# Weight loads of the later stages issued from GpSimd instead of SyncE in a two-layer transformer kernel

## The chip, the cores and the metric

The kernel runs on 8 cores of one Trainium2 chip. Each core takes two of the sixteen sequences and needs nothing from the others. The metric is the device time of the slowest core, in microseconds (us).

## The reference

The input is `x` of 16 x 512 x 128 in float32. Two layers follow, each an attention part and a mixture of experts:

```python
# layer 0, attention with a relative bias
xn = layernorm(x); q, k, v = heads(xn @ Wq.T) / sqrt(8), heads(xn @ Wk.T), heads(xn @ Wv.T)
x = x + (softmax(causal(q @ k.T + rel[:, clip(i - j, 0, 128)])) @ v) @ Wo.T      # 16 heads of 8
# layer 0, latent attention with rotary positions, then one of 4 experts of width 512
x = x + latent_attention(rmsnorm(x))
x = x + one_expert(rmsnorm(x))             # argmax of x @ gate_w.T; W1, relu, W2
# layer 1, attention without a mask, q scaled by a learned metric
x = x + metric_attention(x)                # the metric: tanh(tanh(v @ W1.T + b1) @ W2.T + b2)
# layer 1, 32 experts of width 64, the best 8 of the best 4 groups, and a shared expert
x = x + routed_experts(x) + shared_expert(x)
```

The kernel holds the order of the sums and the projections, but computes both kinds of layer 0's attention from the same normalised input where the algebra lets it, with queries and keys split into three bfloat16 parts that are stacked.

## The kernel before

**Stages.** For each of its two sequences (b = 0, 1; 512 tokens) a core runs a chain of small steps (normalise, project, split, route, the mixtures) and three attentions, each in two halves of 8 heads. A half is called a unit, u = 0 to 5; attention 0 has the relative bias, attention 1 is the latent one, attention 2 has no mask. For a unit TensorE makes the scores a first time and VectorE takes their row maxima (items `mx`, lines 570, 584 and 1124), the negated maxima are turned (item `mrow`, L694), copied by ScalarE to `bf16_rows` (L926) and loaded by SyncE as two more rows under the queries (L474). Then the scores are made again transposed (items `st`, L597), with the bias added by VectorE for attention 0 (L1141), ScalarE takes exp (L939), GpSimd masks the latent attention's tiles (L1440), TensorE multiplies with the values (`pv`, L623) and turns the result (`fin`, L710).

**Order.** All steps of both sequences stand in one list, `ORDER`, written out by hand as a string of turns (`TURNS`). Every engine walks this same list and does its own share of each item, so each engine is in order; semaphores tie them together. GpSimd's queue is part of this: what it issues at an item stands before its work for every later item.

**Stacks and scratch.** The split parts of q and k are written to a scratch tensor in HBM by SyncE (`store_parts`, L439) and read back in another layout (`load_stack`, L453), four DMAs of 192 KB in rows of 512 bfloat16 each, that is 1,024 bytes. `q1hi` and `k1hi` are the items that split the latent attention's q and k. At `("k1hi", 1)` SyncE stores three parts of k, waits for all of the sequence's stores of this attention (`scr_w`) and loads the stacks of sequence 1's unit 1. The first item that needs them is `("mx", 1, 1, 3, (0,))`, 23 places further down the list, where TensorE waits on `stk1`.

**The 11 loads.** Right behind these stack loads, in the same branch, SyncE issues the loads of the first mixture's weights (`MOE0`: `gate0`, `only`, `b2row`, `up0`, `down0`) and of all of layer 1's (`LAYER1_WEIGHTS`: `W2`, `router`, `shared`, `gw1`, `uw1`, `dw1`) through `load` (L413). Five of them are 1,024 KB each (rows of 8 KB to each of 128 partitions), the whole is 5,972 KB. TensorE waits for `moe0_in` first at item `gate0`, and for `layer1_in` later. The next thing SyncE has to do behind them is the load of the maxima of sequence 1's unit 0, at `("mrow", 1, 0)`.

**GpSimd around there.** At `k1hi` GpSimd subtracts twice (L1400, L1402); the second gives the last part of k, for which the last store waits. Its next item is `v1`, an addition to the residual (`xt += xn`, L1406), which is needed first at layer 0's second output projection. After that it has nothing until the masking of the first tiles of the latent attention (L1440). VectorE, at the end of a unit's maxima, writes them as two bfloat16 parts (`nmp`): a cast (L1132) and a subtraction of two small tiles of SBUF (L1133).

No DMA of the kernel before is issued by GpSimd; two come from ScalarE (the loads of x) and all the others from SyncE.

Of the kernel before, what the change touches and what calls it, by code (L numbers as in the profile page):

```python
# [17 lines left out]
CORES, BATCHES = 8, 2  # L18
# [251 lines left out]
def layers_kernel(nc, x, out, w0, w1, w1k, w2, m0_up, m0_down, m0_b2, m0_gate, m1_gate_w, m1_up_w, m1_down_w,  # L270
# [5 lines left out]
    with ctx:  # L276
        def sb(name, shape, dt=F32):
# [46 lines left out]
        sem = {n: ctx.enter_context(nc.semaphore(n)) for n in SHARED_EVENTS}  # L324
# [11 lines left out]
        MOE0 = [(gate0, m0_gate), (only, one_expert), (b2row, m0_b2), (up0, m0_up), (down0, m0_down)]  # L336
        LAYER1_WEIGHTS = [(W2, w2), (router, m1_router), (shared, m1_shared), (gw1, m1_gate_w), (uw1, m1_up_w),
                          (dw1, m1_down_w)]
# [4 lines left out]
        def staging(a, b, n):  # L343

            if a == 0 and ("qk0", b) in STAGED_IN_PROBS:
                return staged_in_probs[:, 3 * n:3 * n + 3]
            return (q3, k3)[n][:]
# [12 lines left out]
        def freed(engine, *keys):  # L360

            for slot in range(PAIRS + 1):
                uses = [PLACES[key][1] + 1 for key in keys if PLACES[key][0] == slot]
                if uses:
                    engine.wait_ge(sem[f"free{slot}"], 2 * max(uses))
# [43 lines left out]
        @block.sync  # L409
        def _(sp):  # L410
            def load(pairs, name):
                for t, d in pairs:
                    sp.dma_start(t[:], d).then_inc(sem[name], 16)  # L413

            def load_bias(half):
                heads = slice(half * H // 2, (half + 1) * H // 2)
                sp.dma_start(biasT[:, heads], rel_t[:, heads]).then_inc(sem[f"rel{half}_in"], 16)

            load([(ident, eye)], "ident_in")
            load(CONST, "const_in")  # L420
            load([(W0, w0)], "w0_in")
            load_bias(0)
            load([(W1, w1), (W1k, w1k)], "w1_in")
            sp.dma_start(cosT, rope_cos).then_inc(sem["rope_in"], 16)
            sp.dma_start(sinT, rope_sin).then_inc(sem["rope_in"], 16)
            load_bias(1)
            for m in mem:
                for i in range(2):
                    k0 = 64 * i + ROWS
                    sp.dma_start(m.kst[k0:k0 + MAX_PARTS].rearrange("p s n t -> p (s n t)"), ones)\  # L430
                        .then_inc(sem["ones"], 16)

            def store_parts(b, a, n, parts):

                for part in parts:
                    places = [place for place, stored in enumerate(BLOCKS[n]) if stored == part]
                    apart = places[1] - places[0] if places[1:] else 1
                    src = staging(a, b, n)[:, part, :].unsqueeze(1).broadcast_to((128, len(places), T))
                    sp.dma_start(scr[b, a, n, :, places[0]:places[-1] + 1:apart], src).then_inc(ev[b]["scr_w"], 16)  # L439

            def store_both(b, a, events):
                for n, name, count, parts in events:
                    sp.wait_ge(ev[b][name], count)
                    store_parts(b, a, n, parts)

            def load_stack(b, u, stored):
                a, hf = UNITS[u]
                s = u % 2
                sp.wait_ge(ev[b]["scr_w"], stored * STORED)
                for n, t in enumerate((mem[b].qst, mem[b].kst)):  # L450
                    heads = scr[b, a, n].rearrange("(h d) s t -> h (d s) t", d=DH)[8 * hf:8 * hf + 8]
                    for g in range(2):
                        sp.dma_start(t[64 * g:64 * g + ROWS, s], heads[g::2].rearrange("h r t -> r h t"))\  # L453
                            .then_inc(ev[b][f"stk{s}"], 16)

            def load_weights(b, n):

                turn = WEIGHTED["comb", b, n]
                if turn >= PLACES_OF_WEIGHTS:

                    _, before, tile = list(WEIGHTED)[turn - PLACES_OF_WEIGHTS]
                    sp.wait_ge(ev[before]["weighted"], tile + 1)
                place = turn % PLACES_OF_WEIGHTS
                for half in range(2):
                    row = weights_out[b, 2 * n + half].unsqueeze(0).broadcast_to((64, T))
                    sp.dma_start(weights[64 * half:64 * half + 64, place], row).then_inc(sem[f"weights{place}"], 16)

            def load_max(b, u):

                s = u % 2  # L470
                freed(sp, ("mrow", b, u))
                for g in range(2):
                    r = 64 * g + ROWS
                    sp.dma_start(mem[b].qst[r:r + MAX_PARTS, s],  # L474
                                 mem[b].nmrow[8 * g:8 * g + 8])\
                        .then_inc(ev[b][f"nmax{s}"], 16)

            for item in ORDER:
                kind, b = item[0], item[1]
                if kind == "qk0":  # L480
                    store_both(b, 0, ((0, "hi", 1, (0,)), (1, "hi", 2, (2,)), (0, "mid", 1, (1,)),
                                      (1, "mid", 2, (1,)), (0, "parts0", 1, (2,)), (1, "parts0", 2, (0,))))
                    load_stack(b, 0, 1)
                elif kind == "q1hi":
                    store_both(b, 1, ((0, "hi", 3, (0,)), (0, "mid", 3, (1,)), (0, "parts", 1, (2,))))
                elif kind == "k1hi":
                    store_both(b, 1, ((1, "hi", 4, (2,)), (1, "mid", 4, (1,)), (1, "parts", 2, (0,))))
                    load_stack(b, 1, 2)
                    if b == BATCHES - 1:
                        load(MOE0, "moe0_in")  # L490
                        load(LAYER1_WEIGHTS, "layer1_in")
                elif kind == "qk2":
                    store_both(b, 2, ((1, "hi", 5, (2,)), (1, "parts", 3, (0, 1)), (0, "hi", 6, (0,)),
                                      (0, "parts", 4, (1, 2))))
                    load_stack(b, 4, 3)
                    load_stack(b, 5, 3)
                elif kind == "combT":

                    freed(sp, item)
                    sp.dma_start(weights_out[b], mem[b].combT).then_inc(ev[b]["weights_out"], 16)  # L500
                    sp.wait_ge(ev[b]["weights_out"], 16)

                    sp.wait_ge(sem["biased"], len(BIASED))
                    for n in range(PLACES_OF_WEIGHTS):
                        load_weights(b, n)
                elif kind == "comb" and item[2] + PLACES_OF_WEIGHTS < HT:
                    load_weights(b, item[2] + PLACES_OF_WEIGHTS)
                elif kind == "mrow":
                    load_max(b, item[2])
                elif kind == "st" and item[2] < 2 and item[3:] == (1, 1, len(CAUSAL_STEPS) - 1):  # L510

                    sp.wait_ge(sem["full"], FULL[item] + 1)
                    load_stack(b, item[2] + 2, 2)
                elif kind == "wo" and item[2] == 2:
                    sp.wait_ge(ev[b]["summed"], 2)
                    sp.dma_start(out[b].rearrange("(t p) c -> p t c", p=128), mem[b].xt[:])\
                        .then_inc(ev[b]["out_done"], 16)
            for e in ev:
                sp.wait_ge(e["out_done"], 16)
                sp.wait_ge(e["nmax1"], 3 * LOADED_MAX)  # L520
                sp.wait_ge(e["scr_w"], 3 * STORED)
# [786 lines left out]
        def _(pool):  # L1308
# [48 lines left out]
            for item in ORDER:  # L1357
                kind, b = item[0], item[1]
# [38 lines left out]
                elif kind in ("q1hi", "k1hi"):  # L1397
# [2 lines left out]
                    pool.tensor_tensor(full, full, p3[:, first, :], ALU.subtract).then_inc(e["rest"], 1)  # L1400
                    pool.wait_ge(e["mid"], 2 + n)
                    pool.tensor_tensor(p3[:, lo, :], full, p3[:, 1, :], ALU.subtract).then_inc(e["parts"], 1)  # L1402
                elif kind == "v1":

                    pool.wait_ge(e["xn"], TT)
# [134 lines left out]
```

## Time and profile before

| | us |
|---|---|
| median of 3 runs | 491.23 (489.77 to 492.81) |
| span of the profiled execution, slowest core (core 4) | 486.7 |
| spans of the other cores | 480.4 to 486.6 |

The profiled execution has no reading of the timer of its own beside its span; the median lies 4.5 us above the span, which stands for what lies around the first and the last instruction. The page of the profile prints the rows of core 0 (486.6 us), the rows of the trace further down are those of core 4 (486.7 us), where no other core is named. Engines: PE is TensorE, DVE VectorE, ACT ScalarE, POOL GpSimd, SP SyncE; a "q" behind the name is the engine's instruction queue, which issues DMAs. DMA issues aren't counted as busy. The share of DMA is the mean over a core's 16 DMA engines. PEclk is the clock granted to TensorE as a share of its full 2.4 GHz.

### The profile page before, as it was taken

How to read it: one execution, taken by the hardware profiler on the slowest of the kernel's cores; microseconds unless marked ns; L12 is line 12 of the kernel's file. 1: busy time of each engine (PE TensorE's matmuls, PEld its weight loads, DVE VectorE, ACT ScalarE, POOL GpSimd, SP SyncE). 2: the span in 40 equal slices, each digit the busy share in tenths (PEclk: the TensorE clock that was granted, in tenths of full speed). 3: DMA queues.
4: the chain of work that ended last, by engine and by line, in shares of the span. 5: the costliest groups of instructions: out<-in, count | busy, mean ns of one | idle time of the engine just before them, and what ended most of it. 6: DMA issues, size and time to landing. Idle time of an engine off the chain costs nothing.

```text
span 486.6 us, 8482 instructions; the slowest of 8 cores (480.4 to 486.7 us)
## 1 busy us (share of the span) xinstructions
PE 432.9 (89%) x3082; PEld 185.9 (38%) x3082; DVE 331.4 (68%) x597; ACT 264.1 (54%) x386; POOL 137.7 (28%) x224
## 2 busy tenths in 40 slices
PE   6698868588989899999999979999999999989992
PEld 5355533333444543544444344334333323222121
DVE  3898598978787875663646367778778676676132
ACT  4653233267877775545254436412222787879972
POOL 4366550002243350200220423464343213030011
PEclk9976558879999999999999988999999999999998
DMA  7765529720503000000000451766152100000000
GB/s 197 265 195 165 163 84 289 265 68 3 121 15 67 4 1 1 2 3 0 0 1 0 134 127 57 200 205 150 34 170 84 64 4 1 2 1 2 2 22 22
DMA packets 30512, 38.81 MB, mean 80 GB/s; under 512 B 3516, under 2 KB 24896, under 8 KB 29568
## 3 DMA queue, kind: packets, MB, share of 16 engines
q1 hardware_dynamic: 29416, 37.76, 27.1%
q10 hardware_dynamic: 1056, 0.52, 0.4%
q8 instruction: 24, 0.39, 0.3%
q14 instruction: 16, 0.13, 0.1%
HBM read 27.98 MB, written 10.09 MB: 78 GB/s over the span
## 4 chain that ended last, share of the span: by engine, by line
PE 46%; issue 7%; ACT 6%; DVE 5%; POOL 3%; POOLq 0%; DVEq 0%; ACTq 0%
PE PS L623 7%; PE PS L743 5%; PE PS L819 5%; PE PS L808 4%; PE PS L756 4%; PE PS L597 4%; PE PS L809 4%; ACT probs L939 3%; PE PS L570 3%; PE PS L554 2%; DVE nmax L1124 2%; PE PS L710 1%; PE PS L549 1%; PE PS L777 1%; PE PS L745 1%
## 5 line engine op out<-in xcount | busy, mean ns | idle before, releaser
L1124 DVE TENSOR_REDUCE nmax<-PS 128x2 f32<-128x1024 f32 (+3 forms) x152 | 171.7, 1162 | 30.7 <-PE PS L584 16.6
L939 ACT ACTIVATE probs<-PS 128x1024 f32<-128x1024 f32 (+1 forms) x160 | 142.9, 940 | 56.0 <-DVE PS L1141 38.4
L570 PE MATMUL PS<-kst,qst 48*128 48x512 bf16 (+3 forms) x384 | 64.6, 356 | 14.6 <-ACT probs L939 7.6
L597 PE MATMUL PS<-qst,kst 50*128 50x512 bf16 (+3 forms) x384 | 55.9, 342 | 7.7 <-ACT probs L939 3.5
L623 PE MATMUL PS<-probs,vb 128*9 128x512 f32 (+3 forms) x512 | 55.2, 514 | 2.6 <-ACT probs L939 1.5
L1440 POOL TENSOR_SCALAR_AFFINE_SELECT probs<-probs 128x256 f32<-128x256 f32 x64 | 25.2, 407 | 83.3 <-ACT probs L939 82.7
L1141 DVE TENSOR_TENSOR PS<-PS,biasT 128x512 f32<-128x512 f32 x64 | 36.6, 623 | 11.7 <-PE PS L597 11.5
L1329 POOL TENSOR_TENSOR st<-st,const 128x4 f32<-128x4 f32 x34 | 23.6, 704 | 73.8 <-ACT zb L952 49.1
L570 PEld LDWEIGHTS PS<-kst,qst 48*128 48x128 bf16 x384 | 19.7, 98 | 54.8 <-issue 16.7
L597 PEld LDWEIGHTS PS<-qst,kst 50*128 50x128 bf16 x384 | 15.7, 95 | 57.5 <-ACT probs L939 19.9
L1457 POOL TENSOR_TENSOR t<-t,biasT 128x512 f32<-128x512 f32 x22 | 27.8, 1267 | 32.7 <-DVE t L1305 25.5
L1022 ACT ACTIVATE t<-PS 128x512 f32<-128x512 f32 x24 | 14.3, 597 | 41.7 <-PE PS L809 39.3
L808 PE MATMUL PS<-zaT,gw 128*128 128x512 f32 x64 | 33.8, 610 | 0.2
L809 PE MATMUL PS<-zaT,uw 128*128 128x512 f32 x64 | 32.7, 592 | 0.0
L743 PE MATMUL PS<-zaT,up 128*128 128x512 f32 x64 | 30.5, 599 | 0.0
L1457 POOL TENSOR_TENSOR rq<-rq,biasT 128x512 f32<-128x512 f32 x10 | 12.7, 1266 | 52.6 <-DVE rq L1305 52.6
L1305 DVE TENSOR_TENSOR t<-t,PS 128x512 f32<-128x512 f32 x24 | 16.4, 686 | 13.4 <-ACT t L1022 12.7
L623 PE MATMUL PS<-probs,va 128*9 128x512 f32 (+3 forms) x256 | 23.5, 472 | 2.0 <-ACT probs L939 1.5
L819 PE MATMUL PS<-t,dw 128*128 128x512 f32 x44 | 23.5, 623 | 0.0
L584 PE MATMUL PS<-identb,biasR 64*128 64x64 bf16 x448 | 19.8, 208 | 0.0
L584 PEld LDWEIGHTS PS<-identb,biasR 64*128 64x128 bf16 x448 | 17.2, 107 | 5.6 <-issue 2.9
L809 PEld LDWEIGHTS PS<-zaT,uw 128*128 128x128 f32 x64 | 12.2, 190 | 15.3 <-issue 15.3
(256 smaller groups left out, 597.6 us busy)
## 6 DMA issues: line engine op xcount, KB each, us to landing
biasT<-scratch_weights SPq DMA_DIRECT2D x64, 128.0 KB, 3.4
qst<-scratch_parts SPq DMA_DIRECT2D x24, 192.0 KB, 3.5
kst<-scratch_parts SPq DMA_DIRECT2D x24, 192.0 KB, 4.5
biasT<-in_rel_t SPq DMA_DIRECT2D x2, 1024.0 KB, 11.4
scratch_parts<-q SPq DMA_DIRECT2D x5, 384.0 KB, 4.2
scratch_parts<-k SPq DMA_DIRECT2D x5, 384.0 KB, 2.5
scratch_parts<-q SPq DMA_DIRECT2D x5, 256.0 KB, 3.2
scratch_parts<-k SPq DMA_DIRECT2D x5, 256.0 KB, 2.3
```

What stands on the lines that cost most here:

```text
L570: mm = nc.tensor.matmul(PS[:, place + i, c - keys:c], stack_of(m.qst, i)[:, s, hl // 2, qt * 128:(qt + 1) * 128], stack_of(m.kst, i)[:, s, ...
L584: mm = nc.tensor.matmul(PS[:, place + i, k0:k0 + 64], table, identb[rows, 64 * i:64 * i + 64], start=False, stop=(half == 1 and kt == near ...
L597: mm = nc.tensor.matmul(PS[:, ring + i, c:c + T - q0], stack_of(m.kst, i, ROWS + MAX_PARTS)[:, u % 2, hl // 2, kt * 128:(kt + 1) * 128], s ...
L623: mm = nc.tensor.matmul(PVT[32 * j:32 * j + DH + 1, q0:T], v[:, kt, 8 * hf + 4 * g + j, :], probs[:, tile, j % 2, c:c + T - q0], start=(kt ...
L743: nc.tensor.matmul(PS[:, r + i, :], up0[:, 2 * n + i, :], m.z2T, start=True, stop=False)
L808: nc.tensor.matmul(PS[:, r, :], gw, m.hT, start=True, stop=True)
L809: nc.tensor.matmul(PS[:, r + 1, :], uw, m.hT, start=True, stop=True).then_inc(sem["full"], 1)
L819: nc.tensor.matmul(ACC, lhs, m.hid1[p % HIDDEN], start=(n == HT), stop=(n == HT - 1))\
L939: act.activation(probs[:, n % 4, :, 0:w], PS[:, r:r + 2, 0:w], ACT.Exp, scale=1.0 if a == 0 else RSQ8).then_inc(free, 2)
L1124: dve.tensor_reduce(m.nmax[:, s, qt].rearrange("p (n i) -> p i n", i=2) [:, :, heads[0] // 2:heads[-1] // 2 + 1], PS[:, place:place + 2, 0 ...
L1141: last = dve.tensor_tensor(PS[:, r:r + 2, c:c + w], PS[:, r:r + 2, c:c + w], biasT[:, h:h + 2, 0:w], ALU.add)
L1457: pool.tensor_tensor(hidden, hidden, weights[:, place], ALU.mult).then_inc(e["weighted"], 1)
```

## The change

The 11 `dma_start` leave SyncE's branch for `k1hi` and are issued by GpSimd at the same item of the list, behind its second subtraction, in the same order and with the same semaphores.

```diff
@@ SyncE @@
                 elif kind == "k1hi":
                     store_both(b, 1, ((1, "hi", 4, (2,)), (1, "mid", 4, (1,)), (1, "parts", 2, (0,))))
                     load_stack(b, 1, 2)
-                    if b == BATCHES - 1:
-                        load(MOE0, "moe0_in")
-                        load(LAYER1_WEIGHTS, "layer1_in")
@@ GpSimd @@
                     pool.wait_ge(e["mid"], 2 + n)
                     pool.tensor_tensor(p3[:, lo, :], full, p3[:, 1, :], ALU.subtract).then_inc(e["parts"], 1)
+                    if item == ("k1hi", BATCHES - 1):
+                        for pairs, name in ((MOE0, "moe0_in"), (LAYER1_WEIGHTS, "layer1_in")):
+                            for t, d in pairs:
+                                pool.dma_start(t[:], d).then_inc(sem[name], 16)
```

## Rows read from the trace of the kernel before

**Rows 1.** Spans of all cores and their granted clock.
```profile
core 3: 480.4 us, clock 0.953
core 4: 486.7 us, clock 0.934
```
**Rows 2.** Windows of core 4: busy us (x instructions), PEclk, DMA share, GB/s.
```profile
60.00:95.00 35.00, 22.93 (x288) 11.04 (x290) 32.92 (x43) 12.95 (x17) 4.17 (x4) 0.75 0.72 221
67.00:72.00 5.00, 3.53 (x28) 0.87 (x28) 4.55 (x7) 2.05 (x2) 0.00 (x0) 0.50 0.84 191
76.00:90.00 14.00, 8.75 (x136) 4.88 (x132) 13.77 (x19) 3.65 (x5) 0.00 (x0) 1.00 1.00 316
...
94.00:96.00 2.00, 1.72 (x24) 1.11 (x28) 1.54 (x3) 1.30 (x3) 0.00 (x0) 0.50 0.00 0
```
**Rows 3.** Timeline of SyncE's queue: start, us, what.
```profile
66.18 0.81 SPq L453 DMA_DIRECT2D qst<-scratch_parts  x2
67.03 0.93 SPq L453 DMA_DIRECT2D kst<-scratch_parts  x2
68.00 0.44 SPq L413 DMA_DIRECT2D gate<-in_m_gate  x1
...
69.34 1.31 SPq L413 DMA_DIRECT2D up<-in_m_up  x1
...
75.14 0.71 SPq L413 DMA_DIRECT2D dw<-in_m_down_w  x1
77.48 19.13 SPq L474 DMA_DIRECT2D qst<-bf_rows  x4
```
**Rows 4.** Timeline of ScalarE, the copies of the maxima ahead of their loads.
```profile
76.87 0.59 ACT L926 ACTIVATE bf_rows<-PS 16x512 bf16<-16x512 bf16 x1
...
94.74 0.59 ACT L926 ACTIVATE bf_rows<-PS 16x512 bf16<-16x512 bf16 x1
```
**Rows 5.** Timeline of GpSimd.
```profile
63.27 1.16 POOL L1402 TENSOR_TENSOR k<-t,k 128x512 bf16<-128x512 f32 x1 [0.74 <-ACT k L916]
64.38 1.27 POOL L1406 TENSOR_TENSOR xt<-xt,xn 128x512 f32<-128x512 f32 x1
107.03 0.42 POOL L1440 TENSOR_SCALAR_AFFINE_SELECT probs<-probs 128x256 f32<-128x256 f32 x1 [41.38 <-ACT probs L939]
```
**Rows 6.** The tile gate, the first weights needed: start of its matmuls.
```profile
L554 PE MATMUL PS<-gate,zaT x16: 169/252/253, 171.7 to 203.2; 128*128 128x4 f32 x16
```
**Rows 7.** Timeline of VectorE, both writings of the parts of the maxima.
```profile
64.21 0.25 DVE L1132 CAST nmp<-nmax 128x32 bf16<-128x32 f32 x1
64.49 1.20 DVE L1133 TENSOR_TENSOR nmp<-nmax,nmp 128x32 bf16<-128x32 f32 x1
65.62 1.21 DVE L1124 TENSOR_REDUCE nmax<-PS 128x2 f32<-128x1024 f32 x1
...
87.42 0.18 DVE L1132 CAST nmp<-nmax 128x32 bf16<-128x32 f32 x1
87.64 0.19 DVE L1133 TENSOR_TENSOR nmp<-nmax,nmp 128x32 bf16<-128x32 f32 x1
```
**Rows 8.** DMA of 66 to 68 us: GB/s in 40 slices, issues, KB each, us to landing.
```profile
GB/s 0 0 0 0 0 0 0 0 0 0 0 0 0 0 0 0 0 0 0 0 0 0 0 20 82 123 123 164 266 184 266 205 184 266 246 246 287 266 287 246
...
kst<-scratch_parts SPq DMA_DIRECT2D x2, 192.0 KB, 4.7
```
**Rows 9.** Timeline of TensorE: the last item before and the first behind the stacks' wait.
```profile
75.88 0.39 PE L570 MATMUL PS<-kst,qst 48*128 48x512 bf16 x2
76.10 0.22 PE L584 MATMUL PS<-identb,causal 64*128 64x64 bf16 x4
76.99 0.39 PE L570 MATMUL PS<-kst,qst 48*128 48x512 bf16 x2 [0.66 <-ACT probs L939]
```
**Rows 10.** Timeline of TensorE: the first scores on the maxima loaded at 77.48 us.
```profile
98.29 0.82 PE L597 MATMUL PS<-qst,kst 50*128 50x512 bf16 x8
```

## The prediction

> **What bounds the kernel now.** I began with the spans of the cores: 480.4 to 486.7 us, longer where the granted clock is lower [rows 1]. All of the change lies in one stretch of the list, so the shares of the whole span say little; I read windows next. From 60 to 95 us VectorE is busy for 32.92 of 35 us, TensorE for 22.93, GpSimd for 4.17 [rows 2]: here the row maxima on VectorE bound the kernel, and an engine matters only if it makes VectorE wait. The DMA engines are at a share of 1.00 from 76 to 90 us, at 316 GB/s: that is the 5,972 KB of weights, which have passed by 94 us, where the share is 0.00 [rows 2]. So I read the queues' timelines: what stands behind the 11 loads on SyncE, what GpSimd has to do after the place they move to, and who needs what the DMA engines carry. The chain of waits that ended last gives nothing for this stretch, so this stretch has to be read from such timelines.
>
> **What is removed from SyncE.** The 11 issues run from 68.00 to 75.85 us, 7.85 us in all, 0.71 on average, from 0.43 for small ones to 1.31 for `up0` [rows 3]. The next thing on that queue is issued at 77.48, and its data, the copied maxima, are finished by ScalarE at 76.87 + 0.59 = 77.46 [rows 4]. SyncE had been free for 1.6 us. The issues are hidden, and taking them away gives 0. Behind that load SyncE waits for ScalarE again until 95.3 [rows 3, 4], so nothing further down moves either. What does change for this load: before, it stood behind the weights in the queue. Its reader, the scores at 98.29 us [rows 10], comes about 4 us after the weights have passed, so an earlier landing gives 0 too. Nothing else from SyncE lies in the stretch but the stack loads, which come below.
>
> **What is added to GpSimd.** 11 issues from the end of L1402, at 63.27 + 1.16 = 64.43 us. No row has a DMA issued by GpSimd, so I bound one. From below: SyncE's mean of 0.71 us for these very 11 (7.8 us in all). From above: GpSimd has nothing but the addition L1406 until 107.03, after 41.38 us of idleness [rows 5]; an issue would have to take over 41.38 / 11 = 3.8 us before a mask is late. The nearest rows of GpSimd itself, where its own software loops over a whole tile, are 1.16 and 1.27 us; I take 1.2, so 13.2 us, and the last issue ends at 77.6. Queued behind them stands L1406, 13 us later than before; its result is first wanted with the output projection of the latent attention, after the masks. It costs 0. The weights themselves are wanted at 171.7 us first [rows 6], some 77 us after they land today: their landing gives and costs 0 at any price per issue that keeps the masks in time.
>
> **The small gain.** L1133 took 1.20 us at 64.49 and 0.19 at 87.64 for the same 128x32 tile [rows 7]. At 64.49 GpSimd ran L1402 and then L1406, until 65.65, and L1133 ended at 65.69 [rows 5, 7]: VectorE, with two operands in SBUF, was held until GpSimd's addition was over. With the 11 issues ahead of it, L1406 moves to about 77.6, where VectorE reduces from PSUM, and the next L1133 is 10 us further on. That frees up to 1.20 - 0.19 = 1.0 us of the engine that bounds; some 0.2 of it is lost where VectorE catches up with TensorE's matmuls, so -0.8 us. Its bounds: -1.0, and 0 if GpSimd's issues hold VectorE as the addition did.
>
> **The stack loads.** This is the term that can go against it. Four loads of 192 KB are issued from 66.18 to 67.96 and the last ones land at 67.03 + 4.7 = 71.7 us [rows 3, 8]. Their data begin at 67.2, some 1.0 us behind the first issue: in slices of 0.05 us from 66 on, the 24th is the first with any [rows 8]. They are wanted at 76.99 [rows 9]: 5.3 us of slack. Before, the weights came behind them in the same queue. After, the weights come from another queue which has begun already. The first three loads are small (2, 128 and 2 KB) and harmless; `up0` is the fourth. Its data begin at t = 64.43 + 4 x 1.2 + 1.0 = 70.2 us, with the 1.0 us from issue to data seen on SyncE. What is left of the stacks by then: 768 rows of 1,024 bytes over 16 engines are 48 packets each, in 4.5 us, 10.7 per us, so 16 of 48. If an engine takes one packet of either queue in turn, each of these waits for one of 8,192 bytes, which at 316 GB/s over 16 engines takes 0.41 us [rows 2]. The landing is then L = t + 10.7 x 0.41 x (71.7 - t) = 70.2 + 4.4 x 1.5 = 76.8 us, and TensorE, now 0.8 us earlier, wants them at 76.2. The net effect is the later of the two: max(-0.8, L - 77.0) = -0.2 us. Later small loads of SyncE meet the weights in the same way, 16 rows at most, and have 20 us.
>
> Read by the Trainium skill, "DMA: Bandwidth & Descriptors", section "Queues, rings and completion order", a DMA engine goes round the queues that have work, one packet from each in turn; no row here shows two queues with packets of such different size, and by this rule the sentence on turns above holds as worked out. The same page's "Specifications" give about 1 us to the first byte for a DMA of GpSimd and 0.6 us for one of SyncE; an estimate from these two figures would put t 0.4 us later, which would take the net to -0.8 us, the stacks being through in time.
>
> **The sum.** Issues of SyncE 0, issues of GpSimd 0, addition moved 0, VectorE and stacks together -0.2: the span goes from 486.7 to 486.5 us, and with the 4.5 us around it the median of the runs from 491.23 to 491.0.
>
> **Rivals.** (1) The stacks are late. It is the same place with GpSimd's issues cheaper: at SyncE's 0.71 us, `up0` begins at t = 68.3, L = 68.3 + 4.4 x 3.4 = 83.3, and the first maxima of sequence 1's unit 1 come 6.3 us late on an engine list that is in order, VectorE soon idle behind it: 497.5 us. It decides from t below 70.1, where L passes 77.0; the net passes 1% (4.9 us) where an issue takes less than about 0.8 us. For it: the slack is only 5.3 us and packets of 8 KB take about seven times as long as those of 1 KB. Against: it needs taking turns packet by packet and an issue on GpSimd nearly as cheap as on SyncE. (2) GpSimd's issues hold VectorE as its addition did: L1133 then waits for all 11 of them, 13.2 us from 64.43, so until 77.6 instead of 65.69, 12 us, 503 us. For it: the 1.20 us of [rows 7]. Against: an issue writes descriptors and reads no tile. (3) The masks are late, if an issue costs 5 us: 55 - 41.4 = 14 us, 505; nothing in the rows speaks for so much. (4) Faster: the small gain alone, or with a shift of the granted clock. It is 0.50 in 67 to 72 us and 1.00 from 76 on [rows 2]; cores that run the same list differ by 6.3 us with their clock [rows 1]. Such a shift of 5 us down, 486, needs the clock of the slowest core to change by luck. (5) The change does nothing at all, 491.2: it can't be told from my forecast.
>
> **How the numbers follow.** A change of 1% is 4.9 us, and about what a measurement of this kernel can tell from none. My forecast, with its neighbours down to the bare gain (490.4) and up to a stall of 4.8 us, has 0.80, its own range being 489 to 494. Rival 1 beyond 1% has 0.09, rivals 2 and 3 together 0.05, slower clocks 0.01; rival 4 has 0.05. So faster 0.05, same 0.80, slower 0.15. The range goes from 488.0 (the gain, the spread of the three runs of 1.5 us and a little clock) to 498.0, which takes in rival 1 at SyncE's price; rivals 2 and 3 are left out.
>
> **What would show it.** In the profile of the changed kernel: SyncE's queue is free from 68 us until the load of the maxima, still right behind its copy by ScalarE (right: issue hidden). GpSimd's queue shows 11 issues at about 1.2 us from 64.4 on, then L1406 near 77.6, and the first L1440 still waits for ScalarE. L1133 takes 0.2 us in place of 1.20. The stack loads land later than 4.7 us behind their issue, and TensorE's row for the item at 76.99 names either ScalarE or the stacks' DMA. I am wrong if that row names the DMA with over 2 us, if L1133 grows, if a mask waits for GpSimd's own queue, or if the weights' wait at 171.7 shows up.

## The result and the profile after

| | us |
|---|---|
| median after, 4 runs | 502.28 (500.66 to 504.68) |
| median before beside it, 4 runs | 490.53 (489.77 to 492.81) |
| ratio after to before | 1.0252, 95% interval 1.0228 to 1.0277 |
| spans by core after | 493.2 to 498.5 |

The change makes the kernel 2.5% slower, 11.75 us. The forecast was 491.0, the range 488 to 498, and rival 1 stood at 497.5. In this run time and span are of the same execution, 500.66 and 498.5 us: some 2.2 us lie around the span, so the 4.5 of the forecast held scatter between executions too.

First the queue that got the loads: GpSimd's timeline after the change (core 0, as all rows of after here). Lines 1399, 1403, 1407 and 1441 are L1402, the new issues, L1406 and L1440 of before. It answers to [rows 5].

```profile
64.50 1.15 POOL L1399 TENSOR_TENSOR k<-t,k 128x512 bf16<-128x512 f32 x1 [0.74 <-ACT k L913]
65.60 0.81 POOL L1403 DMA_DIRECT2D gate<-in_m_gate  x1
66.42 0.55 POOL L1403 DMA_DIRECT2D only<-in_one_expert  x1
66.96 0.55 POOL L1403 DMA_DIRECT2D b2row<-in_m_b  x1
67.48 0.56 POOL L1403 DMA_DIRECT2D up<-in_m_up  x1
...
71.20 0.53 POOL L1403 DMA_DIRECT2D dw<-in_m_down_w  x1
71.74 1.28 POOL L1407 TENSOR_TENSOR xt<-xt,xn 128x512 f32<-128x512 f32 x1
118.53 0.42 POOL L1441 TENSOR_SCALAR_AFFINE_SELECT probs<-probs 128x256 f32<-128x256 f32 x1 [45.50 <-ACT probs L936]
```

An issue takes 0.55 us, not 1.2; `up0`, the first large load, is issued at 67.48, when SyncE has only just begun with the stacks. Nothing of GpSimd's own is late: the first mask still waits for ScalarE, for 45.50 us.

SyncE's timeline, which answers to [rows 3]. Its queue is empty behind the stack loads, and the next load is issued at 78.33, again as soon as ScalarE has copied its data (77.71 + 0.59 = 78.30):

```profile
67.42 0.81 SPq L453 DMA_DIRECT2D qst<-scratch_parts  x2
68.28 0.93 SPq L453 DMA_DIRECT2D kst<-scratch_parts  x2
78.33 29.68 SPq L474 DMA_DIRECT2D qst<-bf_rows  x4
```

Then TensorE, which answers to [rows 9], and the landing of the stack loads issued from 67 to 69 us, which answers to [rows 8]:

```profile
76.49 0.39 PE L567 MATMUL PS<-kst,qst 48*128 48x512 bf16 x2
76.72 0.22 PE L581 MATMUL PS<-identb,causal 64*128 64x64 bf16 x4
88.19 0.61 PE L567 MATMUL PS<-kst,qst 48*128 48x512 bf16 x2 [11.25 <-DMA kst<-scratch_parts]
```

```profile
qst<-scratch_parts SPq DMA_DIRECT2D x2, 192.0 KB, 7.3
kst<-scratch_parts SPq DMA_DIRECT2D x2, 192.0 KB, 17.3
```

Both figures are the median of two DMAs, and TensorE needs the later one. The landing times of the two loads of k, shortest, median and longest, before (core 4) and after (core 0):

```profile
DMA to landing us min/median/max: 4.2/4.7/5.3
DMA to landing us min/median/max: 15.3/17.3/19.4
```

Here is the loss. The item that waited 0.66 us for ScalarE before now waits 11.25 us for the stacks, whose last load lands 19.4 us behind its issue in place of 5.3. It is issued at 68.8 us, as the second of the pair that begins at 68.28, so it lands at 88.2, and TensorE goes on at 88.19. Against the end of GpSimd's last subtraction for k1hi (64.43 before, 65.65 after) the item starts 12.56 us later before and 22.54 after: 10.0 us lost. TensorE waits for the stacks on all eight cores, 11.3 to 13.0 us. The windows of after show what it does to the others (columns: stretch, length, busy us of PE, PEld, DVE, ACT and POOL with their instructions, PEclk, DMA share, GB/s):

```profile
75.00:80.00 5.00, 1.94 (x28) 0.74 (x18) 3.78 (x5) 2.81 (x4) 0.00 (x0) 0.84 1.02 296
80.00:85.00 5.00, 0.00 (x0) 0.00 (x0) 0.00 (x0) 0.00 (x0) 0.00 (x0) 0.50 0.95 304
85.00:90.00 5.00, 1.81 (x16) 0.54 (x18) 0.98 (x1) 0.00 (x0) 0.00 (x0) 0.50 0.98 347
60.00:95.00 35.00, 19.06 (x218) 8.13 (x218) 22.81 (x31) 9.56 (x12) 11.44 (x16) 0.61 0.72 222
```

From 80 to 85 us no engine does anything while the DMA engines are busy for 0.95 of the time. VectorE, which bounds this stretch, falls from 32.92 us busy of 35 to 22.81 [rows 2]. Nothing of it comes back: against the same subtraction the first mask comes 42.6 us later before and 52.9 after, 10.3 us more, and the end of the span 10.6 us more. The two spans differ by 11.8; the other 1.2 us lie ahead of the subtraction, where nothing was changed. The granted clock is at 0.50, the lower of its two levels, over the standstill.

VectorE's subtraction of the parts of the maxima, which answers to [rows 7], isn't held any more, though GpSimd's first issue runs beside it:

```profile
65.73 0.19 DVE L1130 TENSOR_TENSOR nmp<-nmax,nmp 128x32 bf16<-128x32 f32 x1
```

Last, how the two queues share the DMA engines: the DMA window from 73 to 76 us (packets of each queue; q0 is GpSimd's, q1 SyncE's).

```profile
DMA packets 217, 0.88 MB, mean 293 GB/s; under 512 B 17, under 2 KB 123, under 8 KB 123
...
q0 software_dynamic: 108, 0.77, 80.8%
q1 hardware_dynamic: 109, 0.11, 15.5%
```

108 packets of one and 109 of the other (the short ones among them signal completions): the queues take turns packet by packet, and since one has packets of 8 KB and the other of 1 KB, the stacks get 0.11 MB while the weights get 0.77.

### The profile page after: what moved, and what is told of

The parts are those of the page before. It is cut to its first block, busy times and chain, and to the rows that moved or that the text cites. A ratio compares the mean times of both kernels' runs of the same rounds, so it can differ in the third digit from the quotient of the medians.

```text
span 498.5 us, 8482 instructions; the slowest of 8 cores (493.2 to 498.5 us)
## 1 busy us (share of the span) xinstructions
PE 432.0 (87%) x3082; PEld 185.4 (37%) x3082; DVE 331.2 (66%) x597; ACT 264.5 (53%) x386; POOL 144.1 (29%) x235
## 4 chain that ended last, share of the span: by engine, by line
PE 44%; issue 6%; ACT 5%; DVE 5%; POOL 3%; DMA 2%; SPq 0%; POOLq 0%; DVEq 0%; ACTq 0%
PE PS L620 7%; PE PS L816 5%; PE PS L805 4%; PE PS L740 4%; PE PS L753 4%; PE PS L594 4%; PE PS L806 4%; PE PS L567 3%; ACT probs L936 3%; DVE nmax L1121 2%; PE PS L551 2%; PE PS L707 1%; PE PS L546 1%; PE PS L774 1%; DMA kst<-scratch_parts 1%
## 5 line engine op out<-in xcount | busy, mean ns | idle before, releaser
L620 PE MATMUL PS<-probs,va 128*9 128x512 f32 (+3 forms) x256 | 25.9, 514 | 1.3 <-ACT probs L936 0.8
L396 ACT ACTIVATE oq<-PS 128x512 f32<-128x512 f32 x20 | 12.0, 598 | 17.4 <-PE PS L620 17.1
```

The source lines that it names most:

```text
L620: mm = nc.tensor.matmul(PVT[32 * j:32 * j + DH + 1, q0:T], v[:, kt, 8 * hf + 4 * g + j, :], probs[:, tile, j % 2, c:c + T - q0], start=(kt ...
```

## The experiments

The theory is that of these rows: each DMA engine takes one packet from each queue that has work, so that the stack loads, of which TensorE has need, crawl behind weights that nobody wants for 100 us. The rivals: GpSimd's issuing is dear in itself; its software queue has precedence; or the other queue's bytes go first whatever their packets.

**e1, the same issues behind a wait.**

```diff
                     if item == ("k1hi", BATCHES - 1):
+                        pool.wait_ge(e["stk1"], LOADED)
                         for pairs, name in ((MOE0, "moe0_in"), (LAYER1_WEIGHTS, "layer1_in")):
```

> GpSimd issues the same 11 loads, but waits first until the stack loads of sequence 1's unit 1 have landed. Theory (the stacks are late because each DMA engine takes one packet of each queue in turn, so that their 1 KB packets wait for 8 KB ones): TensorE's wait of 11.3 us on the stacks' DMA is gone, the issues run from about 73 to 79 us, the stack loads land 4.7 us after their issue again, and the time is that of the kernel before or 0.6 us less, since VectorE's L1130 stays at 0.2 us: ratio to before 0.997 to 1.001. Rival (GpSimd issuing these loads is dear by itself, by its descriptors or by what follows them): the time stays at 1.02 or at least above 1.01, with the loss somewhere behind 79 us.

Measured: ratio 0.9992, 95% interval 0.9963 to 1.002. GpSimd's timeline and TensorE's of this kernel:

```profile
73.21 0.81 POOL L1404 DMA_DIRECT2D gate<-in_m_gate  x1 [8.58 <-DMA kst<-scratch_parts]
...
78.79 0.53 POOL L1404 DMA_DIRECT2D dw<-in_m_down_w  x1
79.33 1.28 POOL L1408 TENSOR_TENSOR xt<-xt,xn 128x512 f32<-128x512 f32 x1
```

```profile
76.77 0.39 PE L567 MATMUL PS<-kst,qst 48*128 48x512 bf16 x2 [0.85 <-ACT probs L936]
```

The 11 issues, their order, their engine and their bytes are those of the change, 7.6 us later, and the whole loss is gone: TensorE waits for ScalarE again, and the loads of k land 4.5 and 5.2 us behind their issue. No cost of GpSimd's issuing can be told from nothing within the interval. That rival is out as the cause.

**e2, the same loads from ScalarE.**

```diff
@@ ScalarE, behind the second copy at k1hi; nothing is left of it on GpSimd @@
+                    if b == BATCHES - 1:
+                        for pairs, name in ((MOE0, "moe0_in"), (LAYER1_WEIGHTS, "layer1_in")):
+                            for t, d in pairs:
+                                act.dma_start(t[:], d).then_inc(sem[name], 16)
```

> ScalarE issues the 11 loads at the same item, behind its second copy for k1hi, so the weights come from a hardware queue of another engine. Theory (turns between any two queues): the stack loads land as late as with GpSimd, near 88 us; the issues take ScalarE some 7 us from 64.5, which makes its exponentials at 68 us 4 us late, so that the wait on the DMA is shorter (about 7 us) but the time is 501 to 504 us again. Rival (only GpSimd's software queue goes ahead of SyncE's): the stacks land near 73 us, no wait on their DMA, and only ScalarE's 4 us are lost: about 495.

Measured: 504.88 us in one run, 14.8 above the median of before. The DMA window from 85 to 88 us and the wait on core 7 (q10 is ScalarE's queue):

```profile
q10 hardware_dynamic: 114, 0.84, 83.0%
q1 hardware_dynamic: 115, 0.11, 15.7%
```

```profile
94.15 0.61 PE L567 MATMUL PS<-kst,qst 48*128 48x512 bf16 x2 [11.00 <-DMA kst<-scratch_parts]
```

114 packets to 115, between two hardware queues: it isn't GpSimd's queue that has precedence, ScalarE's takes its turn just so. But the turns begin late. From 76 to 80 us the counts were far from equal:

```profile
q10 hardware_dynamic: 473, 1.01, 90.9%
q1 hardware_dynamic: 53, 0.05, 7.6%
```

The stacks were issued from 74.10 us on, and SyncE's queue has no packet from 74 to 78 us; in the kernel before, the first came 1.0 us behind the issue. What holds the first packets of a load back while another queue is busy, no run here shows. The time is just above what was expected and its split is another. The stacks land near 94 us, not 88, for this reason and because the weights also delay the last store of k to the scratch: the 128 KB took 8.5 us to land, in place of 1.7, SyncE waited for it until 74.10, and only then issued the stacks. ScalarE's exponentials came 6.1 us late, and TensorE still waited 9.8 to 11.0 us.

**e3, 1.3 us later.**

```diff
@@ GpSimd: from item k1hi to v1, behind the addition @@
                     pool.tensor_tensor(m.xt[:], m.xt[:], m.xn[:], ALU.add).then_inc(e["acc"], 1)
+                    if item == ("v1", BATCHES - 1):
+                        ...
```

> GpSimd issues the 11 loads behind the addition of item v1 instead of ahead of it, 1.3 us later. Theory (turns by packet; landing L = t + 4.4 (E - t), so each us by which the large loads begin later saves 3.4 us): the wait on the stacks' DMA falls from 11.3 us to 6 to 8 us, L1130 is back at 1.2 us, and the time is 5 us below the changed kernel's, 496 to 499. Rival (the stacks wait for all of the weights, whatever has begun first): the wait changes by about 1 us at most.

Measured: 491.97 us in one run, and TensorE's wait on the stacks is 1.1 to 6.4 us on seven cores (2.9 in the mean) and absent on one. The slowest core:

```profile
82.68 0.61 PE L567 MATMUL PS<-kst,qst 48*128 48x512 bf16 x2 [6.36 <-DMA kst<-scratch_parts]
```

The direction is right, the size is not: the mean wait of all eight cores fell from 11.8 to 2.5 us, by 9.3, where 3 to 5 were expected. The issue of `up0` is only 1.2 us later (3.04 us behind the end of GpSimd's subtraction for k1hi, in place of 1.82), but its data are later by more: in DMA windows of 0.25 us the 16th packet of 8 KB has passed 4.7 us behind that subtraction after the change and 7.5 us here, in the mean of the cores. Compare about the same distance from the subtraction, some 5.4 to 6.6 us, here (core 5, 70 to 71 us):

```profile
q1 hardware_dynamic: 188, 0.18, 94.1%
q0 software_dynamic: 7, 0.00, 0.7%
```

and after the change (core 0, 71 to 72 us):

```profile
q0 software_dynamic: 27, 0.22, 78.5%
q1 hardware_dynamic: 23, 0.02, 10.6%
```

At 3.4 us for each us of the start, these 2.8 us make an estimate of 9.5 us, which is what came. So the slope of the formula agrees if t is taken from the data, and the step from issue to data isn't the fixed 1.0 us that I had put in. Why the data came so late isn't shown; in e2 the loads that were issued second began late too. The rival, a wait that hardly depends on the start, is out.

**e4, the first five loads alone.**

```diff
@@ GpSimd issues MOE0 at k1hi, SyncE behind its stack loads @@
+                    if b == BATCHES - 1:
+                        load(LAYER1_WEIGHTS, "layer1_in")
```

> GpSimd issues only the first mixture's five loads, two of them of 1 MB; SyncE issues the six of layer 1 behind the stack loads as before. Theory (turns by packet): 2 x 128 packets of 8 KB over 16 engines are 16 per engine ahead of the stacks' packets, 16 x 0.41 = 6.6 us, the stacks land near 79.5 us and TensorE waits 2 to 4 us in place of 11.3; the time is 492 to 495. Rival (a fixed price of the software queue): the wait stays at 11 us or vanishes.

Measured: 494.69 us in one run; the wait is 4.0 to 7.7 us by core, here on the slowest:

```profile
81.76 0.61 PE L569 MATMUL PS<-kst,qst 48*128 48x512 bf16 x2 [6.20 <-DMA kst<-scratch_parts]
```

A third of the bytes makes half of the wait. It is over what the theory gave (2 to 4 us), by about 3 us. The DMA engines moved 260 GB/s from 71 to 78 us there, under the 316 that I had reckoned with, which makes some 1.5 us, and the last stack load lands about 1 us later than the median that I had started from (see below). The rest stays open. The rival, a fixed price, is out: the wait neither stayed nor vanished.

**e5, shorter rows.**

```diff
                             for t, d in pairs:
-                                pool.dma_start(t[:], d).then_inc(sem[name], 16)
+                                n = 8 if t in BIG else 1
+                                for c in range(n):
+                                    part = slice(c * HT // n, (c + 1) * HT // n)
+                                    pool.dma_start(*((t[:, part], d[:, part]) if n > 1 else (t[:], d)))\
+                                        .then_inc(sem[name], 16)
```

`BIG` holds `up0`, `down0`, `gw1`, `uw1` and `dw1`; TensorE's waits for the weights count the added DMAs (not shown).

> GpSimd issues the same weights at the same place with no wait, but each of the five 1 MB loads as eight loads of 128 KB, so that their rows, and packets, are 1 KB like those of the stacks: 46 issues at 0.54 us, some 25 us, the same bytes. Theory (one packet of each queue in turn): the stacks' packets now wait for 1 KB ones, the stack loads take twice as long at most, land 2 to 3 us later than in the kernel before (75 to 76 us) and TensorE waits for them 0 to 1 us; the time is 489 to 493, ratio 0.998 to 1.005. Rival (the other queue's bytes go first, whatever their packets): TensorE's wait on the stacks stays at 8 us or more and the ratio above 1.015.

Measured: ratio 1.0036, 95% interval 1.0012 to 1.0061, so 0.4% slower than before and 2.1% faster than the change. TensorE waits 0.8 to 2.6 us on seven cores. The same bytes, from the same queue, begun at the same moment, no longer starve the stacks. This run alone doesn't put out the rival that the other queue's bytes go first, as GpSimd hands over only 128 KB for each 0.54 us of issuing, an estimate of 243 GB/s, and leaves room under the 316. What puts it out are the equal counts of packets after the change (108 to 109), where the weights' queue always had work. What I had expected of the packets was not quite right, as the DMA window from 76 to 80 us shows:

```profile
DMA packets 505, 1.24 MB, mean 311 GB/s; under 512 B 152, under 2 KB 218, under 8 KB 505
...
q0 software_dynamic: 431, 1.18, 95.7%
q1 hardware_dynamic: 74, 0.07, 6.9%
```

505 - 218 = 287 packets are of 2 to 8 KB, and GpSimd's 1.18 MB over 287 are 4.1 KB each: four rows of 1 KB went in one packet. So the stacks' packets waited for 4 KB at a time, which is why the loads of k took 9.3 us to land in place of the 7 or so that I had expected. The lower rate of the weights helps the stacks too; the two effects, smaller packets and slower issuing, aren't told apart here.

**e6, SyncE issues the weights ahead of the stacks.**

```diff
                     store_both(b, 1, ((1, "hi", 4, (2,)), (1, "mid", 4, (1,)), (1, "parts", 2, (0,))))
-                    load_stack(b, 1, 2)
                     if b == BATCHES - 1:
                         load(MOE0, "moe0_in")
                         load(LAYER1_WEIGHTS, "layer1_in")
+                    load_stack(b, 1, 2)
```

> SyncE issues everything, as in the kernel before, but the 11 loads stand ahead of the four stack loads in its queue. Theory (what counts is what the stacks stand behind or beside, not the engine that issues): the stack loads are issued near 73 us and land behind all of the weights, near 90 us or later; TensorE waits 13 to 16 us for them and the time is 503 to 508, worse than with GpSimd, whose weights only take turns. Rival (the loss is of GpSimd's issuing): 491 to 494.

Measured: 504.62 us in one run, the wait 14.9 to 17.2 us:

```profile
95.31 0.61 PE L570 MATMUL PS<-kst,qst 48*128 48x512 bf16 x2 [16.50 <-DMA kst<-scratch_parts]
```

The stacks are issued from 73.09 us on and come behind all 5,972 KB, as the weights came behind the stacks in the kernel before. The one run is 14.9 us above the median before beside it, where the change lost 11.75, with no second queue and no GpSimd in it. So the loss doesn't need GpSimd: what counts is what the urgent load stands behind or beside.

**e7, only the small gain.**

```diff
@@ the kernel before, GpSimd @@
                     pool.wait_ge(e["xn"], TT)
+                    if b == 1:
+                        pool.wait_ge(e["nmax_parts"], 1)
                     pool.tensor_tensor(m.xt[:], m.xt[:], m.xn[:], ALU.add).then_inc(e["acc"], 1)
```

> The kernel before, with the weights issued by SyncE, and one change: GpSimd's addition of item v1 for sequence 1 waits until VectorE has written the parts of the maxima (L1130 of the changed kernel, L1133 of the kernel before). Theory (the addition holds VectorE's subtraction of two SBUF tiles for 1.0 us): that subtraction takes 0.2 us in place of 1.2, the items behind it come 0.4 to 0.6 us earlier, and the ratio is 0.998 to 1.000, which five rounds may not tell from 1. Rival (the 1.2 us has another cause): it stays at 1.2 us.

Measured: ratio 0.9997, 95% interval 0.9974 to 1.002. The subtraction on VectorE, and the addition behind it:

```profile
65.89 0.19 DVE L1133 TENSOR_TENSOR nmp<-nmax,nmp 128x32 bf16<-128x32 f32 x1
```

```profile
66.23 1.27 POOL L1408 TENSOR_TENSOR xt<-xt,xn 128x512 f32<-128x512 f32 x1 [0.41 <-DVE nmp L1133]
```

The 1.0 us is real in its place, and the cause is shown: with the addition behind it, the subtraction takes 0.19 us. In the time of the kernel it can't be told from nothing. Neither e1 nor this kernel beats the one before.

## Why the prediction was wrong

**SyncE's issues cost 0: right.** With them gone the next load is issued behind ScalarE's copy as before.

**GpSimd's issues cost 0: right for what it meant,** the work queued behind them. The first mask waits 45.50 us for ScalarE, the addition moved to 71.74, and the weights of the first mixture are used at 183.2 us with no wait on a DMA.

**The price of an issue: this is the term that failed most.** I took 1.2 us, from GpSimd's own operations on whole tiles of 128x512. It measured 0.55, and 0.81 for the first, which is under even the lower bound: SyncE's mean of 0.71 was no bound for another engine. The nearer rows were SyncE's for the same 11 DMAs, from 0.34 to 1.36 us and 0.44 or less for five of them: an issue handles descriptors and no tile, which I wrote myself against rival 2 and didn't apply to this price. By the formula 3.4 us of stall hang on each us of the start. I had written that the tipping point lay at t = 70.1, and had placed t at 70.2, just on the side of it that led to no effect. With the measured prices t = 64.43 + (68.04 - 65.65) + 1.0 = 67.8, where 68.04 is the end of the issue of `up0` after the change and 65.65 that of the subtraction; L = 67.8 + 4.4 x 3.9 = 85.0, a stall of 8.0 us and a time of 499.2, outside the range.

**The landing of the stacks alone: a second term that failed.** I took 71.7 us, from the start of the first load of k and the median of both landings. The second is issued at 67.5 and lands after 5.3 us, at 72.8 (the row of landing times above). So the slack was 4.2 us and not 5.3, and even with my own 1.2 us per issue the formula gives L = 70.2 + 4.4 x 2.6 = 81.6, a stall of 4.6 us, where I had written none.

**The mechanism was right, the formula holds within 3 us.** With the measured price and 71.7 it gives a stall of 8.0 us, with 72.8 it gives L = 67.8 + 4.4 x 5.0 = 89.8, a stall of 12.8; the item came 10.0 us later. Part of the gap is that the formula counts only the packet of the other queue and not the stacks' own; the turn as measured, 16 engines x 3 us / 108, is 0.44 us for a pair of packets in place of 0.41. Another part is the step from issue to data, which I had fixed at 1.0 us and which e2 and e3 show to be longer at times. Packets in turn, which stood in the prediction as a condition, are shown by 108 to 109 and by 114 to 115. The Trainium skill, "DMA: Bandwidth & Descriptors", section "Queues, rings and completion order", has this rule, and both rows agree with it. I had weighed the rule and given the case that follows from it 0.09 beyond 1%. The price of rival 1, 6.3 us, was that of 0.71 us per issue and of 71.7; the loss was 11.75.

**The small gain of 0.8 us:** L1130 took 0.19 us in place of 1.20, as said. The item at 76.49 comes 10.84 us behind the end of GpSimd's subtraction, before it was 11.45 [rows 5, 9]: 0.6 us, given away at once in the wait on the stacks. In e1 and e7, where it isn't given away, no run shows it in the total. On cores 0 and 2 of the kernel before, the subtraction took 0.19 us already, as the addition didn't fall on it there.

**Rivals 2 and 3 are out:** VectorE wasn't held by the issues (0.19 us for L1130), and no mask was late. Rival 1 is what happened.

**The chances.** With the nearest rows for an issue at the lower end of my bounds and the last landing at 72.8, where even 1.2 us per issue gives a stall of 4.6, the case "slower" should have stood at half or more, and the range have ended above 500.

## What to carry to other kernels

A load moved to another queue leaves the order it had in the old one: ask of every transfer that was in front of it who waits for it, and whether it now shares the DMA engines with the moved bytes. The queues here took turns by packet and not by byte, so a load in 8 KB rows takes most of the engines from one in 1 KB rows; bulk loads belong in the queue behind the urgent one, or behind a wait for its landing (e1), or in short rows (e5). Where an effect hangs on one unmeasured price with a tipping point inside its bounds, forecast from the nearest row of the same kind of instruction, and widen the range to both sides of that point. And where a wait ends with the last of several DMAs, take the longest landing and the last issue, not the median and the first.

## What the runs showed of the hardware that I had not expected

A plain DMA costs GpSimd 0.53 to 0.56 us of issuing, whether of 2 KB or of 1 MB, and 0.81 the first time; SyncE took 0.34 to 1.36 for the same ones (core 4 of the kernel before). Four rows of 1 KB of one GpSimd load travel in one packet of 4 KB (e5), while SyncE's rows of 1 KB are a packet each: 842 packets for 768 rows, their completions and a load of maxima in the trace of before. The Trainium skill, "DMA: Bandwidth & Descriptors", section "SWDGE vs HWDGE vs iDMA", has packets of preferably up to 4,096 bytes; the 4.1 KB of e5 agree with it for GpSimd's queue, and the 8 KB packets of the change itself (217 - 123 = 94 of them from 73 to 76 us) show that a single longer row isn't cut. The step from issue to first data isn't fixed: 1.0 us for the stacks in the kernel before, some 4 us for the same loads in e2, where a second queue was busy. And a bulk load from a second queue delays stores too: in e2 a store of 128 KB took 8.5 us in place of 1.7, and what was to be read back from it was late before its own load began.
